# A grouped-norm convolution: set-up matmuls in four row tiles, and one image in four stored from GpSimd's queue

**Profile.** The page is one execution under the profiler, slowest core; times in us unless marked ns, Lnnn a source line. Parts: engine busy times, 40 slices in busy tenths (PEclk is TensorE's granted clock), DMA queues, the critical chain, the costliest instruction groups (busy, mean ns, idle before and its releaser), DMA issues.

```text
span 2198.9 us, 74115 instructions
## 1 busy us (share of the span) xinstructions
PE 2141.8 (97%) x25688; PEld 1557.5 (71%) x25688; DVE 1868.0 (85%) x2723; ACT 1875.3 (85%) x3074; POOL 1494.4 (68%) x1285
## 2 busy tenths in 40 slices
PE   6899999999999999999999999999999999999997
PEld 5577777777777777777777777767777777777775
DVE  2788888888888888888888888888888888888886
ACT  3988888888888888888888888889889889889881
POOL 1477766777766777766777767777767777667775
PEclk9999999999999999999999999999999999999998
DMA  9499999999999999999999999999999999999995
GB/s 170 108 244 253 250 257 253 252 254 254 254 255 252 254 252 260 252 252 255 253 253 255 254 255 255 251 253 256 252 251 256 250 253 255 252 255 251 256 250 149
DMA packets 1114422, 538.50 MB, mean 245 GB/s; under 512 B 65697, under 2 KB 1114281, under 8 KB 1114281
## 3 DMA queue, kind: packets, MB, share of 16 engines
q1 hardware_dynamic: 1114288, 537.32, 98.5%
HBM read 268.62 MB, written 268.44 MB: 244 GB/s over the span
## 4 chain that ended last, share of the span: by engine, by line
PE 36%; POOL 36%; issue 22%; ACT 2%; SPq 2%; POOLq 1%; DVE 1%; DMA 1%; ACTq 0%; DVEq 0%
POOL xt L417 31%; PE wide L208 26%; PE crossed L215 8%; POOL bands L411 4%; PE wide L308 2%; PE totals L272 1%; SPq L159 1%; POOLq L415 1%; SPq L165 1%; ACT unused L348 1%; ACT u L366 1%; DMA xt<-x_dram 0%; ACT unused L334 0%; DVE patches L459 0%; DVE z L476 0%
## 5 line engine op out<-in xcount | busy, mean ns | idle before, releaser
L208 PE MATMUL wide<-patches,bands 64*64 64x480 f32 x12288 | 1937.7, 572 | 10.3 <-DVE patches L459 8.1
L417 POOL TENSOR_TENSOR xt<-xt,z 128x532 f32<-128x532 f32 x1024 | 1337.1, 1322 | 654.5 <-DVE z L476 653.8
L208 PEld LDWEIGHTS wide<-patches,bands 64*64 64x64 f32 x12288 | 980.6, 132 | 244.0 <-issue 28.1
L215 PE MATMUL crossed<-patches,bands 64*64 64x128 f32 x12288 | 989.3, 273 | 14.2 <-DVE z L476 2.5
L215 PEld LDWEIGHTS crossed<-patches,bands 64*64 64x64 f32 x12288 | 751.7, 132 | 311.1 <-issue 265.7
L467 DVE STREAM_TRANSPOSE z<-wide 128x960 f32<-128x960 f32 x512 | 605.8, 1183 | 195.0 <-PE wide L208 180.7
L459 DVE STREAM_TRANSPOSE patches<-u 128x1216 f32<-128x1216 f32 x512 | 718.7, 1404 | 6.9 <-ACT u L366 6.9
L348 ACT ACTIVATE unused<-xt,minus_mean 128x1024 f32<-128x1024 f32 x512 | 588.8, 1150 | 22.0
L366 ACT ACTIVATE u<-xt,shift,scale 128x1024 f32<-128x1024 f32 x512 | 594.4, 1232 | 2.0 <-DVE shift L448 1.4
L334 ACT ACTIVATE unused<-xt 128x1024 f32<-128x1024 f32 x512 | 543.9, 1062 | 43.0 <-DMA xt<-x_dram 25.1
L476 DVE STREAM_TRANSPOSE z<-crossed 64x256 f32<-64x256 f32 x1024 | 458.5, 448 | 45.7 <-PE crossed L215 9.9
(11 more groups left out here) (20 smaller groups left out, 144.7 us busy)
## 6 DMA issues: line engine op xcount, KB each, us to landing
xt<-x_dram SPq DMA_DIRECT2D x2048, 128.0 KB, 3.2
out_dram<-xt SPq DMA_DIRECT2D x2048, 128.0 KB, 2.7
xt<-tap_select_dram SPq DMA_DIRECT2D x1, 160.0 KB
xt<-taps_dram SPq DMA_DIRECT2D x1, 8.0 KB
mask<-band_mask_dram SPq DMA_DIRECT2D x1, 15.0 KB
```

The lines of the kernel that those rows point to most:

```text
L208: return nc.tensor.matmul(wide[halves[half], (j * CG + c) % WIDES, 0:WIDE * BLK], weights(c, rows, shift, half), moving(j, c, rows, shift) ...
L215: return nc.tensor.matmul(crossed[halves[1 - half], (j * PAIRS + c // 2) % CROSSINGS, at:at + CROSSED * BLK], weights(c, rows, shift, half ...
L417: nc.gpsimd.tensor_tensor(result, result, z[:, c % ZR, :, 0:OUTW], ALU.add).then_inc(added, 1)
```

**Timings so far.**

| what | value |
|---|---|
| time, median of 3 runs | 2199.9 us (2198.48 to 2203.06) |
| the profiled execution | 2200.69 us, its span 2198.9 us |
| TensorE busy | 2141.8 us, 97% |
| ScalarE busy | 1875.3 us, 85% |
| VectorE busy | 1868.0 us, 85% |
| GpSimd busy | 1494.4 us, 68% |
| DMA queue of SyncE | 537.32 MB, 98.5% of 16 engines' span |
| DMA issues, loads / stores | 2048 / 2048 of 128 KB, all from SyncE |

**Computes.**

```python
def _build_rpdc_kernel(weight):            # weight: 256 x 1 x 3 x 3
    tap = weight.reshape(C, 1, 9)[:, :, 1:]
    buf = jnp.zeros((C, 1, 25), dtype=weight.dtype)
    buf = buf.at[:, :, POS_IDX].set(tap)
    buf = buf.at[:, :, NEG_IDX].set(-tap)
    return buf.reshape(C, 1, 5, 5)

g = x.reshape(16, 32, 8, 128, 128)
m, s = jnp.mean(g, axis=(2, 3, 4), keepdims=True), jnp.var(g, axis=(2, 3, 4), keepdims=True)
gn = ((g - m) / jnp.sqrt(s + 1e-5)).reshape(x.shape)
out = x + conv_general_dilated(gn, _build_rpdc_kernel(weight), (1, 1), [(2, 2), (2, 2)],
                               feature_group_count=256)
```

**Patch.** The tap rows are laid out in four row groups of 32 partitions, so that each set-up matmul of a turn of four has its own rows and its own bank of `wide`. Constants, and two images of the first quad, are loaded from ScalarE's queue. VectorE takes the sums of quads 1 and 2 of the first group, and the order of the first statistics changes. Image 3 of each quad but the last is stored by four transfers issued by GpSimd, one behind each of the first four adds of the next quad. The last quad is stored in two halves of four channels, the second half from SyncE and ScalarE.

```diff
-        scratch = xt[0:TAPS, SLOTS - 2:SLOTS].rearrange("p k c w -> p (k c w)")
-        select_t = scratch[:, 0:NJ * P].rearrange("t (j k) -> t j k", j=NJ)
-        taps_t = scratch[:, NJ * P:NJ * P + C]
+        scratch = xt[:, SLOTS - 1].rearrange("p c w -> p (c w)")[:, 0:TURNS * 2 * P + C]
+        tap_rows = [slice(q * BLK, q * BLK + TAPS) for q in range(QR)]
...
+        def store_half(engine, b, half):
+            c = slice(half * CG // 2, (half + 1) * CG // 2)
+            for q in QUADRANTS:
+                engine.dma_start(out_q[G - 1, QUADS - 1, b, q][:, c], image(T - 1, b)[q * BLK:(q + 1) * BLK, c])\
+                    .then_inc(stored[b], 16)
...
+            def reload(t, b):
+                if t + SLOTS < T:
+                    if b < QB - 1:
+                        sp.wait_ge(stored[b], (t + 1) * 16 * QR)
+                    else:
+                        sp.wait_ge(last_stored[t % SLOTS], (t // SLOTS + 1) * 16 * QR)
+                    load(sp, t + SLOTS, b)
...
-            def reload(t, b):
-                if t + SLOTS < T:
-                    sp.wait_ge(stored[b], (t + 1) * 16 * QR)
-                    load(t + SLOTS, b)
-            sp.dma_start(select_t, tap_select).then_inc(consts_in, 16)
-            sp.dma_start(taps_t, taps).then_inc(consts_in, 16)
-            sp.dma_start(mask[:, :], band_mask).then_inc(consts_in, 16)
             for t in range(SLOTS):
-                if t == SLOTS - 2:
-                    sp.wait_ge(period_made, NJ)
+                if t == SLOTS - 1:
+                    for q in range(QR):
+                        sp.wait_ge(period_made[q], 2 * TURNS)
                 for b in range(QB):
-                    load(t, b)
-            for t in range(T):
+                    if t > 0 or b % 2 == 0:
+                        load(sp, t, b)
+            for t in range(T - 1):
                 store(t, 0)
                 store(t, 1)
                 store(t, 2)
                 reload(t, 0)
-                store(t, 3)
                 reload(t, 1)
                 reload(t, 2)
                 reload(t, 3)
-            for b in range(QB):
-                sp.wait_ge(stored[b], T * 16 * QR)
+            for half in range(2):
+                sp.wait_ge(added, (T - 1) * CG + (half + 1) * CG // 2)
+                for b in range(QB if half == 0 else QB // 2):
+                    store_half(sp, b, half)
+            for b in range(QB - 1):
+                sp.wait_ge(stored[b], (T + 1) * 16 * QR)
+            sp.wait_ge(stored[QB - 1], 2 * 16 * QR)
+            for t in range(T - 1 - SLOTS, T - 1):
+                sp.wait_ge(last_stored[t % SLOTS], (t // SLOTS + 1) * 16 * QR)
...
-            pe.wait_ge(consts_in, 48)
-            for j in range(NJ):
-                if j >= 4 and j % 2 == 0:
-                    pe.wait_ge(period_kept, j // 2 - 1)
-                nc.tensor.matmul(wide[:, j // 2 % 2, j % 2 * C:(j % 2 + 1) * C], select_t[:, j, :], taps_t,
-                                 start=True, stop=True).then_inc(period_made, 1)
-            pe.wait_ge(ones_set, 2)
-            pe.wait_ge(sum_made, QB)
-            total(lower, slice(1, 2), 1)
-            total(upper, slice(1, 2), 1)
+            pe.wait_ge(consts_in, 16 * (QR + 1))
+            for turn in range(TURNS):
+                for k in range(2):
+                    for q in range(QR):
+                        if turn > 0 and k == 0:
+                            pe.wait_ge(period_kept, (turn - 1) * QR + q + 1)
+                        chosen = scratch[tap_rows[q], (turn * 2 + k) * P:(turn * 2 + k + 1) * P]
+                        nc.tensor.matmul(wide[:, q, k * C:(k + 1) * C], chosen, scratch[tap_rows[q], TURNS * 2 * P:TURNS * 2 * P + C],
+                                         start=True, stop=True).then_inc(period_made[q], 1)
+                if turn == 2:
+                    pe.wait_ge(ones_set, 2)
+                    pe.wait_ge(sum_made, QB)
+                    total(lower, slice(1, 2), 1)
+                    total(upper, slice(1, 2), 1)
             pe.wait_ge(square_made, QB)
+            total(lower, slice(0, 1), 2)
+            total(upper, slice(0, 1), 2)
             pe.wait_ge(sum_made, 2 * QB)
-            total(lower, slice(0, 2), 2)
-            total(upper, slice(0, 2), 2)
+            total(lower, slice(1, 2), 3)
+            total(upper, slice(1, 2), 3)
...
+            for q in range(QR):
+                act.dma_start(scratch[tap_rows[q]], taps[q]).then_inc(consts_in, 16)
+            act.dma_start(mask[:, :], band_mask).then_inc(consts_in, 16)
+            load(act, 0, 1)
+            load(act, 0, 3)
             act.wait_ge(ones_set, 2)
             nc.scalar.activation(spare[:, :], ones[:, 0:1], ACT.Sqrt)
             for b in range(QB):
...
             make_mean(0, 0)
             for b in range(QB):
                 squares(0, 0, b)
+            take_root(0, 0)
             for b in range(QB):
-                sum_x(1, 1, b)
-            after_event(-1, -1)
+                normalize(0, 0, b)
+            make_mean(1, 1)
+            for b in range(QB):
+                squares(1, 1, b)
             in_steps(act, after_event, 5, 2 * SLOTS, 3)
+            act.wait_ge(added, T * CG)
+            for b in range(QB // 2, QB):
+                store_half(act, b, 1)
...
+            def store_last(t, j, q):
+                if q == 0:
+                    pool.wait_ge(added, (t + 1) * CG)
+                g = (t - j) // QUADS + j // QUADS
+                rows = slice(QUADRANTS[q] * BLK, (QUADRANTS[q] + 1) * BLK)
+                pool.dma_start(out_q[g, j % QUADS, QB - 1, QUADRANTS[q]], image(j, QB - 1)[rows])\
+                    .then_inc(last_stored[j % SLOTS], 16)
             def quads(t, j):
                 for c in range(CG):
                     add(t, j, c)
+                    if c < QR and not (isinstance(t, int) and t == 0):
+                        store_last(t - 1, j - 1, c)
                     if j % QUADS == QUADS - 1 and not (isinstance(t, int) and t == T - 1):
                         band(t + 1, (t - j) // QUADS + (j + 1) // QUADS, c)
...
-            for k in range(SLOTS - 2):
+            def sum_of(t, b):
+                dve.wait_ge(loaded[t][b], 16 * QR)
+                dve.wait_ge(totals_made, 2 * t - 1)
+                nc.vector.tensor_reduce(sums[:, 1, b:b + 1], image(t, b), mybir.AxisListType.XY, ALU.add)\
+                    .then_inc(sum_made, 1)
+            for k in range(SLOTS - 1):
                 clear_gaps(k)
-            dve.wait_ge(consts_in, 48)
-            for j in range(0, NJ, 2):
-                dve.wait_ge(period_made, j + 2)
-                made = wide[:, j // 2 % 2, 0:2 * C].rearrange("p (j c) -> p c j", j=2)
-                nc.vector.tensor_copy(periods[:, :, j:j + 2], made).then_inc(period_kept, 1)
-            for k in range(SLOTS - 2, SLOTS):
-                clear_gaps(k)
+            for turn in range(TURNS):
+                for q in range(QR):
+                    dve.wait_ge(period_made[q], turn * 2 + 2)
+                    at = (turn * QR + q) * 2
+                    made = wide[:, q, 0:2 * C].rearrange("p (j c) -> p c j", j=2)
+                    nc.vector.tensor_copy(periods[:, :, at:at + 2], made).then_inc(period_kept, 1)
+            clear_gaps(SLOTS - 1)
+            sum_of(1, 0)
             scale_of(0)
+            for b in range(1, QB):
+                sum_of(1, b)
+            sum_of(2, 0)
             dve.wait_ge(zeros_set, ZEROS)
             for p in range(AHEAD):
                 to_patches(0, 0, p)
+            for b in range(1, QB):
+                sum_of(2, b)
```

More of the change, by code:

```diff
@@ L21 @@
 NJ = DIAGS * PERIOD
+TURNS = NJ // (2 * QR)
 CG = 8
@@ L44, with preact_conv @@
 CROSSINGS = 2
-def preact_conv(nc, x, taps, tap_select, band_mask, out):
+def preact_conv(nc, x, taps, band_mask, out):
     B, C, H, W = x.shape
@@ L104, in preact_conv @@
         stored = [sem(f"stored{b}") for b in range(QB)]
+        last_stored = [sem(f"last_stored{k}") for k in range(SLOTS)]
         consts_in = sem("consts_in")
@@ L108, in preact_conv @@
         bands_zeroed = sem("bands_zeroed")
-        period_made = sem("period_made")
+        period_made = [sem(f"period_made{q}") for q in range(QR)]
         period_kept = sem("period_kept")
@@ L153, in in_steps, with load @@
                 quads(t, t)
+        def load(engine, t, b):
+            for q in QUADRANTS:
+                engine.dma_start(image(t, b)[q * BLK:(q + 1) * BLK], x_q[t // QUADS, t % QUADS, b, q])\
+                    .then_inc(loaded[t % SLOTS][b], 16)
+        def store_half(engine, b, half):
+            c = slice(half * CG // 2, (half + 1) * CG // 2)
+            for q in QUADRANTS:
+                engine.dma_start(out_q[G - 1, QUADS - 1, b, q][:, c], image(T - 1, b)[q * BLK:(q + 1) * BLK, c])\
+                    .then_inc(stored[b], 16)
         @block.sync
         def _(sp):
[L157 to L160, removed]
+            def reload(t, b):
```

(22 more changed lines are left out.)

**After the run.** About level: a run takes 0.43% less time than it did.

| | before | after |
|---|---|---|
| time, median of 6 runs | 2199.6 us (2197.4 to 2203.9) | 2191.0 us (2190.3 to 2193.7) |
| ratio after to before, 95% interval | | 0.9957 (0.9946 to 0.9967) |
| span of the profiled execution | 2198.9 us | 2189.5 us |
| first convolution matmul starts | 60.91 us | 38.28 us |
| from there to the end of the last add | 2127.4 us | 2142.0 us |

The kernel is faster by 8.6 us. The last three lines come from the timelines and add up to the span: the convolution starts 22.6 us earlier, then runs 14.6 us longer, and the end is 1.4 us shorter, together 9.4 us. A second profile of the changed kernel has 38.1, 2142.6 and 8.3 us in these lines, so the end is the least sure of the three.

A forecast was written before the change was run, and what follows sets the result against it. TensorE was taken as the limit after the change, giving back none of the set-up's gain. 2199.9 - 28 (set-up) - 4 (last stores) + 10 (GpSimd) = 2178, stated as 2180 us; range 2145 to 2245 us.

The forecast's parts named there:

- the sum's three terms: Set-up, 28 us gained; the last quad's stores, 4 us gained; GpSimd's issues in steady quads, 10 us lost.
- Set-up, said to gain 28 us: Chain ahead of the first convolution matmul: first patches, and TensorE, at 31 to 33 us instead of 60.91.
- The step that VectorE's 20 copies of taps are the limit, and end near 21 us: Set-up: with taps in four row groups, 20 copies at 0.69 us set the limit, ending near 21 us, not 41.3.
- The step that the first totals come near 16 us: Set-up: TensorE's first totals, for which ScalarE waits, come near 16 us, when quad 0 has landed.
- GpSimd, said to cost 10 us: Steady quads with bands: four issues make GpSimd 0.5 to 0.9 us late; 0.3 us reach TensorE, 31 times.
- One sign was misread: Steady quads: VectorE already waiting for GpSimd at times, up to 0.5 us, given beside GpSimd's 15.3 of 16.6 us with bands.
- Relief of SyncE's queue: Steady quads: 32 transfers fill 16.3 of 16.6 us; moving four relieves SyncE; shortening every quad gives the range's 2145 us.
- Last stores, said to gain 4 us: End of the kernel: the last quad's 16 transfers behind the last add, 0.51 us each, are halved: about 4 us.
- The rival of the forecast: Band quads: an issue holds GpSimd 1 us or more, 2.5 us late through z, 78 us lost, about 2245; slower 0.35.

**Why the prediction had the side right and the gain more than twice too large.**

The forecast was 2180 us, a gain of 20; measured was 2191.0 us, a gain of 8.6 (0.43%), inside the range of 2145 to 2245. Each of the sum's three terms was there and each was sized too well: in the profiles the set-up brought 5.4 us less, GpSimd cost 4.6 us more and the last stores brought 2.6 us less. **The main cause of the small gain: the new set-up starts the convolution 22.6 us earlier, and the transfers that GpSimd issues in the one quad of four where it also makes bands give 14.6 us of it back.** With no transfer in those quads, and three quarters of them left in the others, the kernel took 2176.7 us against 2191.3, and the stretch of the convolution, from its first matmul to the last add, was 2126.9 us instead of 2142.0. Chips don't explain that: on the chip of the 2126.9 us, a kernel with all of GpSimd's transfers and a reordered set-up had a stretch of 2144.0 us.

- *Set-up, said to gain 28 us: 22.6.* This is the largest miss. The step that VectorE's 20 copies of taps are the limit, and end near 21 us, failed: they ended at 28.96. Four copies take 2.49 us, but a turn takes 3.84, since the matmul loop went over all four row groups before it took the second matmul of any, and that of group 0 stands in TensorE's order behind a wait for the copy of group 3. The step that the first totals come near 16 us failed too: the first mean came at 20.6, because SyncE loaded quad 1 beside ScalarE's two images of quad 0. With both put right the first matmul came at 34.4 us instead of 38.3, still over the 31 to 33 that were forecast. Of these 3.9 us, 2.9 are there at the first mean, and the other 1.0 where VectorE makes the scale, which comes 1.5 us behind ScalarE's root in the changed kernel and 0.5 with the order put right.
- *GpSimd, said to cost 10 us: 14.6 longer in the stretch.* The mechanism was the forecast one: late through the four channels of `z`, in the quads with bands. An issue was priced as SyncE's, 0.51 us, and takes 0.59, with 0.61 to the next instruction in these quads. The quad with bands had been taken as 0.3 us longer; it is 0.42 longer (16.58 to 17.00), 31 times, 13 us. The rest is spread over the other quads. GpSimd filling a buffer for 0.58 us behind each of the first four adds, with no transfer of its own, lengthened the stretch by 6.6 us. One sign was misread: the waits of VectorE for GpSimd before the change, up to 0.5 us, were taken as those of the quads with bands, but 24 of the 25 lie in the quad ahead of them, and the change left them as they were. That did no harm: GpSimd's own time in the quads with bands, 15.3 of 16.6 us, gave the place by itself.
- *Relief of SyncE's queue, counted as zero in the sum: right in the first runs, not in the later ones.* The change removed every wait for a load behind the set-up, but in the first profile of the kernel before these were 15.5 of the 25.1 us, and cost little: with none left behind the set-up, and no transfer from GpSimd in the quads with bands, the stretch was 2126.9 us against 2127.4. In a later profile, the same kernel waited 57.3 us for loads, its stretch took 2141.8 us and the kernel 2215.6. Beside another later run the change gained 24 us (2215.1 to 2191.3), of which the set-up's earlier start explains nearly all if the stretch before was again near 2141.8: in the changed kernel it was 2142.6. The same kernel took 2211 to 2216 us in all later runs, on three chips; what made the first ones 2199.6 us is not shown.
- *Last stores, said to gain 4 us: 1.4, and 2.3 in a second profile.* Halving leaves 1.05 MB behind the last add only if nothing else is queued. SyncE's queue at the end of the changed kernel, whose last add ends at 2180.28 us, and the windows there (us, busy of PE, PEld, DVE, ACT, POOL, clock, DMA share, GB/s):

```profile
2174.92 12.74 SPq L166 DMA_DIRECT2D out_dram<-xt  x24
```

```profile
2175.00:2180.00 5.00, 0.90 (x12) 0.66 (x7) 2.08 (x3) 0.00 (x0) 4.83 (x4) 0.76 0.77 193
2180.00:2185.00 5.00, 0.00 (x0) 0.00 (x0) 0.00 (x0) 0.00 (x0) 0.28 (x1) 0.50 0.90 221
2185.00:2190.00 5.00, 0.00 (x0) 0.00 (x0) 0.00 (x0) 0.00 (x0) 0.00 (x0) 0.50 0.47 110
```

From 2180 on 5 x 221 and 5 x 110 GB/s move 1.65 MB: 0.6 MB of the first halves stood ahead of the second halves. SyncE's 24 issues take 0.53 us each, so the 16 of the first halves, begun at 2174.92, last some 3 us past the last add, and its second halves wait behind them.

The rival of the forecast, an issue of 1 us or more with 78 us lost, had the right place and nearly twice the price. What stays open: GpSimd's time was not tried at the full length of an issue without a transfer. By an estimate from the lengths of the fill and the issue (four times 0.07 us, against quads 0.26 us longer), the transfer itself adds next to nothing to the quads with bands.

**What to carry to other kernels.**

An engine's share of the span (GpSimd 68%) says nothing of where new work fits: look for the stage in which it is full, one quad in four here, and keep the work out of that one. Before an issue is moved to another engine, ask what the issue holds there and what stands behind it in order. In a loop over independent row groups, the inner loop decides whether one group's wait holds up the next group's work, since an engine waits in program order: with both matmuls of a row group side by side, VectorE's idle time ahead of its copies fell from 1.35 to 0.37 us.

**What the runs showed of the hardware.**

A transfer of 128 KB holds GpSimd for 589 ns, where SyncE's 12 took 6.12 us, 0.51 each, in the kernel before. From the page of the changed kernel, the queues (packets, MB, share of 16 engines):

```profile
q1 hardware_dynamic: 972864, 468.94, 91.4%
q0 software_dynamic: 24384, 66.62, 12.0%
```

GpSimd's transfers go in 48 packets each (24384 / 508), SyncE's in some 270 (972864 / 3588, the halves among them). The rate of the steady quads is the same either way, 252 GB/s in the changed kernel and 254 in the one before, between 1000 and 1200 us. The Trainium skill, page "DMA: Bandwidth & Descriptors", section "Issuing engines are not separate DMA queues", says that transfers from all issuing engines run on the same 16 DMA engines and interleave, and that a second issuer saves only issue time. The rates agree. What did change is when loads land: with image 3 of three quads in four stored by GpSimd, ScalarE's waits for loads were 5.8 us on the chip where they were 24.7 with all stores from SyncE.

The kernel before, in which one queue carries every transfer, was also the one whose time differed most between runs at different times (2199.6 us at first, 2211 to 2216 later); the changed one took 2191.0 and 2191.3. That the full queue is the reason is not shown.
